# A decoder layer on one core: where the causal mask of the self maxima is added, and where the latent values are issued

### What is the reference?

```python
# latent attention, 16 heads of 64, keys and values from a latent of 64
attn = einsum('bqhd,bkhd->bhqk', q, k) / sqrt(64)
attn = softmax(where(mask, attn, neg_inf))          # causal, 512 x 512
y = einsum('bhqk,bkhd->bqhd', attn, v)
# mixed attention, 16 heads of 16
att = where(causal, q @ k.T * scale, -inf)          # self, 512 x 512
y = softmax(att) @ v
y = y + softmax(qc @ kc.T * scale) @ vc             # cross, 512 x 1601
```

### What was edited?

In latent attention the values of key blocks 0 and 1 are both issued after the scores of block 3, and those of blocks 2 and 3 of the step before both after the scores of block 1. In mixed attention the mask matmuls of the jobs "both" and "self" are gone; VectorE's reduce of these jobs becomes a combined add and reduce that reads a mask tile in SBUF, one operation for each row of scores, so that a "both" job has two. The scratch that this kind of operation writes gets one slot for each slot of the ring, and the wait of the "leap" read for the read before it is gone.

```diff
@@ latent attention, the body of a step on TensorE
                 for j in range(TT):
                     scores(it, k, j, one)
-                    if j >= 2:
-                        values(it, k, j - 2)
-                    elif it > 0:
-                        values(it - 1, (k - 1) % K, j + 2)
-                        if j == 1:
-                            sums(it - 1, (k - 1) % K)
+                    if j == TT - 1:
+                        for n in range(TT - 2):
+                            values(it, k, n)
+                    elif j == 1 and it > 0:
+                        for n in range(TT - 2, TT):
+                            values(it - 1, (k - 1) % K, n)
+                        sums(it - 1, (k - 1) % K)
@@ mixed attention
-        larger = r.sb("d_larger", [P, S], F32)
+        larger = r.sb("d_larger", [P, RING, S], F32)
+        future = r.sb("d_future", [P, S], F32)
...
+            nc.vector.memset(future[:, 0:S - P], 0.0)
+            nc.vector.tensor_copy(future[:, S - P:S], g["mask_n"][:, :]).then_inc(ks_set, 1)
+            dve.wait_ge(ks_set, K + K)
+
+            def masked_max(out, slot, lo, hi):
+                w = hi - lo
+                return nc.vector.tensor_tensor_reduce(larger[:, slot, lo:hi], pM[:, slot, lo:hi], future[:, S - w:S], -1.0, FAR,
+                                                      ALU.add, ALU.min, out)
...
                 if kind == "both":
-                    nc.vector.tensor_reduce(negm[k][:, a * 2 * TT + t:(a + 1) * 2 * TT:TT], pM[:, slot, 0:2 * w].rearrange("p (j n) -> p j n", j=2),
-                                            AX.X, ALU.max, negate=True).then_inc(job_read, 1)
+                    masked_max(negm[k][:, c:c + 1], slot, 0, w)
+                    masked_max(negm[k][:, c + TT:c + TT + 1], slot, w, 2 * w).then_inc(job_read, 1)
                 elif kind == "self":
-                    nc.vector.tensor_reduce(negm[k][:, c:c + 1], pM[:, slot, 0:P * (t + 1)], AX.X, ALU.max,
-                                            negate=True).then_inc(job_read, 1)
+                    masked_max(negm[k][:, c:c + 1], slot, 0, P * (t + 1)).then_inc(job_read, 1)
...
                 elif kind == "leap":
                     dve.wait_ge(risen, x + 1)
-                    dve.wait_ge(job_read, reads[number])
-                    nc.vector.tensor_tensor_reduce(larger[:, :], pM[:, slot, :], rise[:, x % RISES, :], -1.0, FAR, ALU.add, ALU.min,
+                    nc.vector.tensor_tensor_reduce(larger[:, slot, :], pM[:, slot, :], rise[:, x % RISES, :], -1.0, FAR, ALU.add, ALU.min,
                                                    part[k][:, c, 1:2]).then_inc(job_read, 1)
@@ mixed attention, TensorE, job "both"
-                    diagonal = pM[:, slot, 0:2 * w].rearrange("p (j n) -> p j n", j=2)[:, :, P * t:w]
-                    for s in range(2):
-                        last = nc.tensor.matmul(diagonal, g["id_half"][half(a, 64), s, :],
-                                                g["mask_n_half"][half(a, 64), s, :].unsqueeze(1).broadcast_to([64, 2, P]),
-                                                start=False, stop=s == 1, skip_group_check=True)
@@ job "self"
-                    for s in range(2):
-                        last = nc.tensor.matmul(pM[:, slot, P * t:w], g["id_half"][half(a, 64), s, :], g["mask_n_half"][half(a, 64), s, :],
-                                                start=False, stop=s == 1)
-                    last.then_inc(job_done, 1)
+                                     start=True, stop=True).then_inc(job_done, 1)
```

More of the change, by code:

```diff
@@ L1282, in read @@
                     t, a = job[1:]
-                    w = P * (t + 1)
-                    nc.vector.tensor_reduce(negm[k][:, a * 2 * TT + t:(a + 1) * 2 * TT:TT], pM[:, slot, 0:2 * w].rearrange("p (j n) -> p j n", j=2),
-                                            AX.X, ALU.max, negate=True).then_inc(job_read, 1)
+                    w, c = P * (t + 1), a * 2 * TT + t
+                    masked_max(negm[k][:, c:c + 1], slot, 0, w)
+                    masked_max(negm[k][:, c + TT:c + TT + 1], slot, w, 2 * w).then_inc(job_read, 1)
                 elif kind == "self":
@@ L1312, in read @@
                             nc.vector.memset(part[0][:, :, NB - 1:NB], FAR).then_inc(ks_set, 1)
-                            dve.wait_ge(ks_set, K + K)
+                            dve.wait_ge(ks_set, K + K + 1)
                 elif kind == "turn":
@@ L1394, in make @@
                     for j in range(2):
-                        nc.tensor.matmul(pM[:, slot, j * w:(j + 1) * w], qs[k][half(a, PARTS), j, t * P:(t + 1) * P], ks[k][half(a, PARTS), j, 0:w],
-                                         start=j == 0, stop=False, skip_group_check=True)
-                    diagonal = pM[:, slot, 0:2 * w].rearrange("p (j n) -> p j n", j=2)[:, :, P * t:w]
-                    for s in range(2):
-                        last = nc.tensor.matmul(diagonal, g["id_half"][half(a, 64), s, :],
-                                                g["mask_n_half"][half(a, 64), s, :].unsqueeze(1).broadcast_to([64, 2, P]),
-                                                start=False, stop=s == 1, skip_group_check=True)
+                        last = nc.tensor.matmul(pM[:, slot, j * w:(j + 1) * w], qs[k][half(a, PARTS), j, t * P:(t + 1) * P], ks[k][half(a, PARTS), j, 0:w],
+                                         start=True, stop=True)
                     last.then_inc(job_done, 1)
@@ L1406, in make @@
                     nc.tensor.matmul(pM[:, slot, 0:w], qs[k][half(a, PARTS), j, t * P:(t + 1) * P], ks[k][half(a, PARTS), j, 0:w],
-                                     start=True, stop=False)
-                    for s in range(2):
-                        last = nc.tensor.matmul(pM[:, slot, P * t:w], g["id_half"][half(a, 64), s, :], g["mask_n_half"][half(a, 64), s, :],
-                                                start=False, stop=s == 1)
-                    last.then_inc(job_done, 1)
+                                     start=True, stop=True).then_inc(job_done, 1)
                 elif kind == "rise":
```

### Where does the old version spend its time?

How to read it: one execution, slowest core, us unless ns; L and a number is a source line. 1 busy time by engine, 2 the same in 40 slices (tenths; PEclk the granted TensorE clock), 3 DMA queues, 4 the chain that set the end, 5 groups by cost and what they waited for, 6 DMA issues and landing times. The chain is left out here.

```text
span 3077.7 us, 49548 instructions
## 1 busy us (share of the span) xinstructions
PE 2764.8 (90%) x17954; PEld 1617.1 (53%) x17954; DVE 2132.1 (69%) x5062; ACT 1565.5 (51%) x2101; POOL 674.4 (22%) x729
## 2 busy tenths in 40 slices
PE   6979999997898878999999999999999999753497
PEld 5755555554665644444444444444444444343487
DVE  5758888885435436778878878888888888266453
ACT  1423333332222221777777777777777778410232
POOL 0017777776000001000000000000000000033322
PEclk8989999998999995999999999999999999865799
DMA  5874445543798886243343344244334432221253
GB/s 199 301 235 131 134 131 136 136 131 107 236 318 298 294 286 127 59 96 73 71 96 77 70 93 91 67 83 96 73 71 96 82 72 41 79 79 44 62 124 64
DMA packets 276612, 389.27 MB, mean 126 GB/s; under 512 B 50605, under 2 KB 166667, under 8 KB 272176
## 3 DMA queue, kind: packets, MB, share of 16 engines
q1 hardware_dynamic: 258544, 358.11, 43.4%
q0 software_dynamic: 8640, 11.58, 1.8%
q10 hardware_dynamic: 9216, 16.78, 1.5%
HBM read 225.33 MB, written 164.86 MB: 127 GB/s over the span
## 5 line engine op out<-in xcount | busy, mean ns | idle before, releaser
L1363 ACT ACTIVATE d_prob<-d_pS 128x1024 f32<-128x1024 f32 (+4 forms) x1088 | 1002.4, 953 | 395.9 <-PE d_pS L1451 210.0
L1294 DVE TENSOR_REDUCE d_part<-d_pM 128x1 f32<-128x512 f32 x1040 | 674.3, 686 | 70.1 <-PE d_pM L1422 47.9
L1469 PE MATMUL d_pY<-d_prob,d_v 128*32 128x512 f32 (+4 forms) x4352 | 545.8, 574 | 0.6 <-ACT d_prob L1363 0.6
L1451 PE MATMUL d_pS<-d_qc,d_kc 49*128 49x512 f32 (+1 forms) x1664 | 536.9, 458 | 8.3 <-ACT d_prob L1363 8.3
L1422 PE MATMUL d_pM<-d_kc,d_qc 48*128 48x512 f32 x1288 | 524.0, 467 | 11.0 <-DMA d_kc<-c1h 4.2
L708 ACT ACTIVATE b_prob<-b_pS 128x1024 f32<-128x1024 f32 (+3 forms) x256 | 180.1, 704 | 346.2 <-PE b_pS L761 346.2
L1422 PEld LDWEIGHTS d_pM<-d_kc,d_qc 48*128 48x128 f32 x1288 | 232.6, 191 | 215.3 <-DVE d_part L1294 139.8
L675 DVE RECIPROCAL b_rec<-b_pY 128x128 f32<-128x128 f32 x256 | 243.1, 952 | 50.0 <-PE b_pY L780 50.0
L1451 PEld LDWEIGHTS d_pS<-d_qc,d_kc 49*128 49x128 f32 (+1 forms) x1664 | 247.6, 183 | 40.2 <-ACT d_prob L1363 29.4
L655 DVE CUSTOM_DVE_ANT_0 b_masked<-b_pM,b_future 128x128 f32<-128x128 f32 (+3 forms) x512 | 220.9, 460 | 23.4 <-PE b_pM L742 17.5
L1263 POOL TENSOR_TENSOR d_z<-d_z,d_mean 128x256 f32<-128x256 f32 x32 | 23.4, 731 | 862.4 <-DVEq L1329 862.4
(11 more groups left out here) (260 smaller groups left out, 4811.0 us busy)
## 6 DMA issues: line engine op xcount, KB each, us to landing
b_q<-q0h SPq DMA_DIRECT2D x128, 256.0 KB, 4.3
d_v<-v SPq DMA_DIRECT2D x32, 1024.0 KB
d_kc<-c1h SPq DMA_DIRECT2D x128, 200.2 KB, 6.8
v<-c_vx SPq DMA_DIRECT2D x32, 768.0 KB
q0h<-a_qh SPq DMA_DIRECT2D x16, 1024.0 KB, 4.6
q0l<-a_ql SPq DMA_DIRECT2D x16, 1024.0 KB, 7.5
b_q<-q0l SPq DMA_DIRECT2D x64, 256.0 KB, 4.1
z<-b_z ACTq DMA_DIRECT2D x64, 256.0 KB, 2.0
```

The lines of the kernel that those rows point to most:

```text
L1294: nc.vector.tensor_reduce(part[k][:, c, n:n + 1], pM[:, slot, :], AX.X, ALU.max, negate=True).then_inc(job_read, 1)
L1363: nc.scalar.activation(prob[0:n, prob_slot(it, c), 2 * j:2 * j + 2, lo:S], pS[0:n, j, :, lo:S], ACT.Exp, scale=HW ** -0.5).then_inc(exp_do ...
L1451: last = nc.tensor.matmul(pS[0:n, j, a, lo:S], keys[k][half(a, PARTS + 1), j, b * P:b * P + n], qry[k][half(a, PARTS + 1), j, lo:S], start ...
L1469: last = nc.tensor.matmul(pY[32 * h:32 * h + 32, lo:S], v[k][0:n, c, 32 * h:32 * h + 32], prob[0:n, prob_slot(it, c), h, lo:S], start=j == ...
```

### What were the times without the change?

| what | value |
|---|---|
| median of three runs | 3080.31 us |
| the profiled execution's own time | 3079.45 us |
| its span | 3077.7 us |
| TensorE matmul busy | 2764.8 us (90%) |
| VectorE busy | 2132.1 us (69%) |
| ScalarE busy | 1565.5 us (51%) |
| TensorE busy of 200 us, 400 to 600 us (latent) | 200.00 us; VectorE 167.16 us |
| TensorE busy of 400 us, 1900 to 2300 us (mixed) | 396.35 us; VectorE 322.77 us, ScalarE 312.25 us |
| granted TensorE clock in these two stretches | 1.00 and 1.00 |

### What did the forecast say?

It took TensorE, with almost no idle time, as the bound in both touched stages, VectorE its neighbour in a short ring. From 3080 us it took 22 (mixed) and 6 (latent), giving 3052 us, range 3018 to 3082.

### Did it help?

Run time went down by 0.94%.

The kernel after takes 3050.87 us (median of four runs, 3049.40 to 3059.78) against 3079.93 us before (3079.07 to 3084.54). The ratio is 0.9906, 95% interval 0.9886 to 0.9925. The profiled execution took 3049.40 us, with a span of 3047.6 us against 3077.7 us.

What follows compares the result with a forecast made beforehand.

Steps and rivals of the forecast that it cites:

- TensorE's gain: Mixed attention: removing the mask matmuls shortens TensorE's path by an estimated 1.2 us a step, some 38 us in 32 steps.
- all blocks as bound by TensorE: Both touched stages: TensorE has almost no idle time; in mixed attention 1.2 us a step was counted over 32 steps.
- the price for a column: Mixed mask matmuls: streaming takes about 59 ns for 128 columns and 118 ns for 256, 1.9 us a step.
- VectorE's cost: Mixed attention: extra mask work of about 1.4 us a step on VectorE leaves half to two thirds of 38 us.
- The wait of the leap read: Mixed attention: the scratch ring gives back part of VectorE's extra time, waits of 1.2 us each in 22 steps.
- Latent attention, forecast 6 us off: Latent stage: new order of values saves up to 13 us in 64 steps, counted as 6 us.
- changes of tile shape that go away: Latent stage: two of four changes a step go away, up to 0.2 us a step in 64 steps, 13 us.
- a discount for waits on VectorE: Latent stage: scores follow each other without values between while VectorE is in its reciprocal chain; 13 us counted as 6.

### Why the prediction came out right, and which of its terms were off

The forecast was 3052 us (3018 to 3082), 22 us off in mixed and 6 us off in latent attention; 3050.87 was measured, with all of the gain of the change in mixed attention. That it came so close, within about 1 us, is luck: about 2.6 us of the gain go with falls of the clock, and another 3.4 us lie in code that the diff does not touch.

**The main cause.** The 24 bf16 mask matmuls of each mixed step left TensorE's path. With the mask left out altogether and nothing else changed, a step took 44.25 us instead of 45.02; with VectorE adding it, 44.34; with VectorE adding it and the wait of the leap read (VectorE's read that adds a second tile to the scores) for the read before it also gone, 44.16. So the move is 0.68 us and the wait 0.18 us of the 0.86 us a step, 25.8 us in 30 full steps. The remaining 2.6 us of the stage's 28.5 go with steps in which the clock fell, which the two profiled executions hold in different number and depth; why is open.

**TensorE's gain, forecast 1.2 us a step, was 0.77.** The forecast sized the streaming from two records (222 and 281 ns, so 59 ns for 128 columns) and discounted it for matmuls that run side by side. The step that failed was to take all blocks as bound by TensorE. Three eighths of the mask columns stand in one interval (from the values of one key block to those of the next) that takes 2.81 us with the masks, without them, and with VectorE adding them: there ScalarE works without a gap for 7.1 us, and TensorE, without the masks, waits 0.20 us for its exponentials instead. In the five intervals that hold the other five eighths the gain is 0.12 to 0.23 us each; five eighths of 1.2 us is 0.75, so the price for a column was about right.

**VectorE's cost, forecast a third to a half of the gain, was 0.09 us a step.** The forecast added up mean durations: two operations of 420 ns and two accumulator reads for one reduce of 688 ns, 1.4 us a step in all. But operations on VectorE overlap: the next starts 0.35 us after an operation of 256 columns whose record is 0.42 us long, and the accumulator read lies inside. Start to start a pair takes 0.70 us where one reduce of 512 columns takes 0.61, so the pair costs 0.09 us more and not 0.3. Two of the four pairs in a step also have rows of 128 columns, which the forecast priced as 256. VectorE's busy share of a 1000 us stretch times the step is 36.6 us with VectorE adding the mask and 36.1 us without any mask, 0.5 us for the whole move, and most of that fell into its idle time, as only 0.09 us reached the path. The Trainium skill says on the page "VectorE: DVE Perf Modes", section "Two Vector instructions with no wait between them", that an operation which writes its accumulator out is two instructions, and gives, as a model, the conditions under which a next one is held until earlier ones have finished; the trace agrees in that the accumulator read is a record of its own, and it shows starts 0.07 us before the earlier record's end, so nothing was held.

**The wait of the leap read, forecast to give back 1.2 us of VectorE's time a step, gave 0.18 us on the path.** The idle time did go (31.3 us to 3.2 us in 1000 us), but only one interval, with four reads of 512 columns, got shorter: 2.87 to 2.70 us, in the run that took only the wait away as well.

**Latent attention, forecast 6 us off, gave nothing.** With the new order alone a step took 8.39 us where it took 8.36, and the stage 535.9 us from its first scores to its last sums where it took 534.4. The forecast held up to 0.2 us a step for changes of tile shape that go away, and a discount for waits on VectorE. Both are there and both were taken too small. Two maxima jobs a step now wait for VectorE's reader of the two-slot ring and start 0.60 us later together; as the step grew by 0.03 us only, the order itself saves about 0.57 us, an estimate from these starts. Two groups of values fewer are four changes of tile shape fewer, so each was worth about 0.14 us. The Trainium skill's page "TensorEngine Tiling (Array Packing)", section "Key Properties", says that a change of tiling mode drains TensorE; the 0.14 us agree with a cost of that kind. One wait shrank from 0.50 to 0.29 us behind its scores when the reciprocals were replaced by copies, and the step to 8.18 us; in the old order the same copies left the step at 8.36. The other wait (0.39 us) stayed; that it is the ring's own round trip is argued from its reader's end, not tested.

So the mechanism of the main gain was right, and the total was right because two errors of opposite sign in mixed attention nearly cancelled, TensorE's gain taken too large and VectorE's cost too large (25.8 us in the undisturbed steps, forecast 22), and because the forecast for latent attention was small.

### What carries over to other kernels?

Cost extra work on VectorE by start-to-start spacing in the timeline, not by summed mean durations: here a reduce of 0.61 us that became two operations with an accumulator read each took 0.70 us, where the summed durations gave 1.0. Before a saving on the busiest engine is multiplied by the number of steps, look block by block for stretches in which another engine has no gap; what is saved there is lost. In a ring of two slots, work of another kind between two producers is not only a change of shape that costs about 0.14 us each way, it is also what covers the reader's time: bunching it trades one for the other, here 0.57 us saved for 0.60 us of later starts.

### What was not expected of the hardware?

A step of before now and then is 3.1 us longer (48.1 instead of 45.0 us), with the granted clock down in one short stretch. TensorE was busy in 19.61 of the 20 us ahead of that stretch and all through it. Such a stretch of the kernel before, and the same place in a step without a fall (columns: busy us and instructions of TensorE, its weight loads, VectorE, ScalarE and GpSimd, granted clock, DMA share, GB/s):

```profile
1320.00:1330.00 10.00, 10.00 (x59) 4.58 (x51) 4.94 (x12) 6.29 (x8) 0.00 (x0) 0.66 1.04 138
1368.00:1378.00 10.00, 10.00 (x83) 5.10 (x78) 7.81 (x17) 8.36 (x11) 0.00 (x0) 1.00 0.97 142
```

A mean of 0.66 is a mixture of the two levels, 2.4 and 1.2 GHz. The fall coincides with the loads of a step (DMA share 1.04), but other steps have such loads (0.97) and no fall of the clock, so the cause stays open.

The size of a fall goes with the change. In the five profiles in which TensorE adds the mask of the maxima, each of the ten such steps is about 3.1 us longer than the others; in the two in which it doesn't and which have such steps (the kernel after, and the one without any mask), each of the five is 1.2 to 1.3 us longer. That the mask matmuls make the difference is not shown. The number of such steps differs between profiles (none to three), which is why the undisturbed step was the better measure here.
